# Scores of four groups in four row tiles of TensorE, and the maxima of the first attention subtracted by GpSimd

### What does this kernel compute?

```python
# layer 0: 32 query heads of 8, 8 key heads
scores = einsum('bkgld,bksd->bkgls', q, k) * scale + mask
out = einsum('bkgls,bksd->bkgld', softmax(scores), v)
...
# layer 3, self and cross: 16 heads of 16
scores = einsum('bhqd,bhkd->bhqk', q, k) / sqrt(16)
scores = scores * mask - 10000.0 * (1.0 - mask)
out = einsum('bhqk,bhkd->bhqd', softmax(scores), v)
```

### Which lines change?

The 128 rows are cut in four tiles of 32, and the keys are masked within a tile only (four heads of 8, or two of 16). The queries are no longer copied or masked: each tile multiplies its own 32 rows of queries and keys and writes to a bank of its own, so a round of four products (eight of half the width in layer 3) gives the scores of four groups. Score banks go from two to four. The scale goes into the eviction of the queries (their bias is scaled ahead). In layer 0 GpSimd subtracts the maxima from the masked scores and ScalarE takes one exponent 512 wide; in layer 3 GpSimd adds the shift that VectorE added, and the four exponents stay. The loop over pairs of sequences is written out in full, and GpSimd splits six parts of the next stage's weights in rounds 4 to 9 of layer 0, which it did after its staging before.

```diff
+    TILES, ROWS = 4, 32
     NG = heads // 4
-    CG = NG // KC
-    BODY = 2 * NG
+    RPS = NG // TILES
+    ROUNDS = B * RPS
+    GROUPS = B * NG
+    SHARE = ROWS // hd
     W = hd + 1
-    LT, LP = 3, 4
-
-    LN, LO, LH, LW, LA = LP + NG, LP + NG, LP + NG + 1, LP + NG + 2, LP + NG + 3
+    NM = 6 if multiply else 8
...
-        keys = sb(name + "_keys", [P, 2, KC, 4, S])
-        qs = sb(name + "_qs", [P, 2, KC, CG, S])
+        group_mask = sb(name + "_group_mask", [P, SHARE])
+        keys = sb(name + "_keys", [P, 2, KC, SHARE, S])
...
+        SB, TB, OB = env.bank[0:4], env.bank[4:6], env.bank[6:8]
...
+            def add_shift(g):
+                b = g // NG if per_sequence else 0
+                pool.wait_ge(masked_done, g + 1)
+                pool.tensor_tensor(masked[:, g % NM, :, :], masked[:, g % NM, :, :],
+                                   shift[:, b, :].unsqueeze(1).to_broadcast([P, 4, S]), ALU.add)\
+                    .then_inc(shifted, 1)
...
+            def subtract_max(g):
+                pool.wait_ge(max_done, g + 1)
+                pool.tensor_tensor(masked[:, g % NM, :, :], masked[:, g % NM, :, :],
+                                   nmax[:, g % NM, :].unsqueeze(2).to_broadcast([P, 4, S]), ALU.add)\
+                    .then_inc(shifted, 1)
...
+            for r in range(ROUNDS):
+                for j in range(TILES):
+                    if multiply:
+                        add_shift(4 * r + j)
+                    else:
+                        subtract_max(4 * r + j)
+                if r == 1:
+                    before.pool_bias(pool)
+                if r % RPS == RPS - 1 and r // RPS + 2 < B:
+                    stage(r // RPS + 2)
+                if pool_after and 4 <= r < 4 + PairWeights.FIRST_PARTS:
+                    pool_after(pool, r - 4)
+                if norm_after and r == last_round(4) + 4:
+                    norm_after.pool_rstd(pool)
...
-                    pe.matmul(SB[s % 2][:, :], qs[:, par, c, i, :], keys[:, par, c, :, :], start=True, stop=True)\
-                        .then_inc(scores_up, 1)
...
+            def scores(r):
+                b, c0 = divmod(r, RPS)
+                pe.wait_ge(staged, KC * (b + 1))
+                wait(pe, masked_done, 4 * r)
+                chunks = [c0] if RPS > 1 else range(KC)
+                n = SHARE * S
+                for i, c in enumerate(chunks):
+                    for j in range(TILES):
+                        rows = slice(ROWS * j, ROWS * (j + 1))
+                        mm = pe.matmul(SB[j][:, i * n:(i + 1) * n], q_all[rows, c, b * S:(b + 1) * S],
+                                       keys[rows, b % 2, c, :, :], start=True, stop=True)
+                        if i == len(chunks) - 1:
+                            mm.then_inc(scores_up[j], 1)
+
+            def turn(g):
+                pe.wait_ge(exp_done, g + 1)
+                bank_free(pe, "probs", g)
+                for h in range(4):
+                    mm = pe.transpose(bank_of["probs", g][:, h * S:(h + 1) * S], probs[:, g % 4, h, :],
+                                      env.ident[:, :])
+                mm.then_inc(turned, 1)
...
+            scores(0)
+            for s in range(LAST_STEP + 1):
+                if s % 4 == 0 and s // 4 + 1 < ROUNDS:
+                    scores(s // 4 + 1)
+                if before.deferred and s < before.STEPS:
+                    before.pe_deferred(pe, s)
+                if s < GROUPS:
+                    turn(s)
+                if s == first_pv:
+                    before.pe_deferred(pe, before.STEPS)
+                    for g in range(s):
+                        values(g)
+                elif first_pv < s <= GROUPS:
+                    values(s - 1)
...
+            def exponents(g):
+                if multiply:
+                    act.wait_ge(max_done, g + 1)
                     wait(act, turned, g - 3)
                     for h in range(4):
-                        ins = act.activation(probs[:, s % 4, h, :], masked[:, s % 4, h, :], ACT.Exp,
-                                             bias=nmax[:, s % 4, h:h + 1])
-                    ins.then_inc(exp_done, 1)
-                    if isinstance(seq0, int):
-                        before.act_deferred(act, s)
-
-            def norm_ahead(s):
-                if s == LP - 1 and ahead:
-                    ahead.act_evacuate(act, 0)
+                        ins = act.activation(probs[:, g % 4, h, :], masked[:, g % NM, h, :], ACT.Exp,
+                                             bias=nmax[:, g % NM, h:h + 1])
+                else:
+                    act.wait_ge(shifted, g + 1)
+                    wait(act, turned, g - 3)
+                    ins = act.activation(probs[:, g % 4, :, :], masked[:, g % NM, :, :], ACT.Exp)
+                ins.then_inc(exp_done, 1)
+
+            def evict_probs(g):
+                act.wait_ge(turned, g + 1)
+                wait(act, pv_done, g - 3)
+                act.activation(probsT[:, g % 4, :], bank_of["probs", g][:, :], ACT.Copy).then_inc(turned_out, 1)
...
-                    dve.scalar_tensor_tensor(masked[:, s % 4, :, :],
-                                             SB[s % 2][:, :].rearrange("p (h n) -> p h n", n=S), scale,
-                                             mask[:, bass.ds(b, 1), :].to_broadcast([P, 4, S]),
-                                             ALU.mult, ALU.mult if multiply else ALU.add)\
-                        .then_inc(masked_done, 1)
-                    wait(dve, masked_done, g + 1)
-                    if multiply:
-                        dve.tensor_tensor(masked[:, s % 4, :, :], masked[:, s % 4, :, :],
-                                          shift[:, bass.ds(b, 1), :].to_broadcast([P, 4, S]), ALU.add)\
-                            .then_inc(shifted, 1)
-                        wait(dve, shifted, g + 1)
-                    dve.tensor_reduce(nmax[:, s % 4, :], masked[:, s % 4, :, :], X, ALU.max, negate=True)\
-                        .then_inc(max_done, 1)
...
+            def apply_mask(g):
+                r, j = divmod(g, TILES)
+                b = g // NG if per_sequence else 0
+                dve.wait_ge(scores_up[j], r + 1)
+                wait(dve, exp_done, g - NM + 1)
+                dve.tensor_tensor(masked[:, g % NM, :, :], SB[j][:, :].rearrange("p (h n) -> p h n", n=S),
+                                  mask[:, b, :].unsqueeze(1).to_broadcast([P, 4, S]),
+                                  ALU.mult if multiply else ALU.add).then_inc(masked_done, 1)
+
+            def maximum(g):
+                dve.wait_ge(shifted if multiply else masked_done, g + 1)
+                dve.tensor_reduce(nmax[:, g % NM, :], masked[:, g % NM, :, :], X, ALU.max, negate=True)\
+                    .then_inc(max_done, 1)
...
+            for r in range(ROUNDS + 3):
+                if r < ROUNDS:
+                    g = 4 * r
+                    apply_mask(g)
+                    apply_mask(g + 1)
+                    maximum(g)
+                    apply_mask(g + 2)
+                    maximum(g + 1)
+                    apply_mask(g + 3)
+                    maximum(g + 2)
+                    maximum(g + 3)
+                for b in range(B):
+                    if last_round(b) + 3 == r:
+                        add_out(b)
+                    if last_round(b) + 1 == r:
+                        normalise(b)
...
```

More of the change, by code:

```diff
@@ L39, with __init__ @@
 class Product:
-    def __init__(self, lhs, rhs, n, out, bias, weights, half, normed):
+    def __init__(self, lhs, rhs, n, out, bias, weights, half, normed, scale=1.0):
         self.lhs, self.rhs, self.n, self.out, self.bias = lhs, rhs, n, out, bias
-        self.weights, self.half, self.normed = weights, half, normed
+        self.weights, self.half, self.normed, self.scale = weights, half, normed, scale
 def make_env(nc, ctx):
@@ L120 @@
 KV_HEADS, GROUP, HD0 = 8, 4, 8
+HD3 = 16
 def place_rows():
@@ L344, in _ @@
             dve.tensor_scalar(inv[:, 0:1], env.col("L1_xattn_bn_var"), 1e-5, None, ALU.add).then_inc(bn, 1)
+            dve.tensor_scalar(env.bq_scaled["a0"][:, :], env.col("L0_xattn_bq"), float(HD0) ** -0.5, None, ALU.mult)
             for n in range(KC * NHALF):
@@ L535, in __init__, with feature_products @@
         self.done = None
-def feature_products(env, w, normed, out, bias):
+def feature_products(env, w, normed, out, bias, scale=1.0):
     jobs = []
@@ L548, in feature_products @@
                 rhs=[(a_hi[:, c, cols], a_lo[:, c, cols]) for c in range(KC)],
-                n=HALF, out=out[:, f, cols], bias=bias[:, f:f + 1], weights=w, half=half, normed=normed))
+                n=HALF, out=out[:, f, cols], bias=bias[:, f:f + 1], weights=w, half=half, normed=normed,
+                scale=scale))
     return jobs
@@ L688, in run @@
                 else:
-                    ins = act.activation(job.out, src, ACT.Identity, bias=job.bias)
```

(187 more changed lines are left out.)

48 lines of the change are left out of this document (7 added, 41 removed).

### What did one profiled run look like?

One profiled execution on the slowest core, in us unless ns is written; L12 is line 12 of the kernel. 1 busy time (PEld: TensorE's weight loads), 2 busy tenths in 40 slices (PEclk: granted clock), 3 DMA queues, 4 the chain that ended last, 5 costly groups with the idle time before them and its releaser, 6 DMA issues. The chain is left out here.

```text
span 1165.6 us, 21705 instructions
## 1 busy us (share of the span) xinstructions
PE 1083.5 (93%) x6789; PEld 920.9 (79%) x6789; DVE 735.3 (63%) x1806; ACT 596.9 (51%) x1742; POOL 312.2 (27%) x375
## 2 busy tenths in 40 slices
PE   6999999889999999979999999987987998799989
PEld 5777777769999999858999999975965777577768
DVE  3366666755666666674555666587636994679683
ACT  2588786445445554424555555533235773467541
POOL 1421250531122222222211222006143311523070
PEclk9899999889999999989999999997988996779789
DMA  3600000210011111001010100004000000000001
GB/s 102 166 24 1 0 0 1 82 37 10 28 37 36 36 36 36 21 18 37 11 38 28 36 9 0 0 1 165 1 1 1 1 0 1 1 1 0 1 1 37
DMA packets 30562, 30.24 MB, mean 26 GB/s; under 512 B 2955, under 2 KB 29478, under 8 KB 30502
## 3 DMA queue, kind: packets, MB, share of 16 engines
q1 hardware_dynamic: 29158, 28.34, 7.9%
q10 hardware_dynamic: 1344, 1.15, 0.3%
HBM read 28.43 MB, written 1.05 MB: 25 GB/s over the span
## 5 line engine op out<-in xcount | busy, mean ns | idle before, releaser
L1444 ACT ACTIVATE la_probs<-bank,la_nmax 128x129 f32<-128x129 f32 x256 | 92.1, 365 | 227.0 <-DVE la_nmax L1524 227.0
L1532 DVE COPY la_probsT<-bank 128x256 f32<-128x256 f32 x128 | 53.8, 420 | 155.7 <-PE bank L1337 155.7
L1227 POOL CAST la_wo_hi<-la_wo_raw 128x512 fp32r<-128x512 f32 x16 | 10.3, 646 | 347.6 <-PE bank L89 347.4
L939 ACT ACTIVATE a_probs<-a_masked,a_nmax 128x128 f32<-128x128 f32 x256 | 81.8, 390 | 25.4 <-DVE a_nmax L1012 25.3
L87 PE MATMUL bank<-la_wo_hi,la_o_lo 128*128 128x256 f32 x256 | 83.1, 325 | 1.2 <-DVE x L1555 1.2
L1350 PE MATMUL bank<-la_probsT,la_v 128*128 128x128 f32 x512 | 80.5, 280 | 3.3 <-DVE la_o_lo L1548 2.7
L1540 DVE TENSOR_SCALAR la_probs_n<-la_probs,la_rinv 128x129 f32<-128x129 f32 x256 | 79.9, 355 | 4.5
L1323 PE MATMUL bank<-la_kT,la_qT 128*128 128x130 f32 x512 | 78.9, 276 | 1.9 <-ACT la_qT L1428 1.0
L87 PE MATMUL bank<-la_w_hi,ctx_lo 128*128 128x256 f32 x256 | 72.8, 284 | 1.7 <-ACT la_v L1435 1.7
L1350 PEld LDWEIGHTS bank<-la_probsT,la_v 128*128 128x128 f32 x512 | 68.0, 193 | 7.3 <-issue 7.0
L1323 PEld LDWEIGHTS bank<-la_kT,la_qT 128*128 128x128 f32 x512 | 67.8, 190 | 6.2 <-issue 5.9
(11 more groups left out here) (327 smaller groups left out, 3200.9 us busy)
## 6 DMA issues: line engine op xcount, KB each, us to landing
la_w_raw<-in_L_xattn_wq SPq DMA_DIRECT2D x16, 256.0 KB, 2.7
la_w_raw<-in_L_xattn_wk SPq DMA_DIRECT2D x16, 256.0 KB, 3.2
la_w_raw<-in_L_xattn_wv SPq DMA_DIRECT2D x16, 256.0 KB, 3.5
la_wo_raw<-in_L_xattn_wo SPq DMA_DIRECT2D x16, 256.0 KB, 2.9
L_xattn_w_fc<-in_L_xattn_w_fc SPq DMA_DIRECT2D x2, 1024.0 KB, 11.3
L_xattn_w<-in_L_xattn_w SPq DMA_DIRECT2D x2, 1024.0 KB, 9.9
ctx_tok<-in_ctx ACTq DMA_DIRECT2D x1, 1024.0 KB, 7.9
x<-in_x SPq DMA_DIRECT2D x1, 1024.0 KB, 6.6
```

The source lines that it names most:

```text
L939: ins = act.activation(probs[:, s % 4, h, :], masked[:, s % 4, h, :], ACT.Exp, bias=nmax[:, s % 4, h:h + 1])
L1444: ins = act.activation(probs[:, b % 2, h, 0:S + 1], SB[b % 2][:, h * T:h * T + S + 1], ACT.Exp, bias=nmax[:, b % 2, h:h + 1], accum_out=de ...
L1532: dve.tensor_copy(probsT[:, (b - LT) % 2, :], TB[:, 0:2 * S]).then_inc(turned_out, 1)
```

### How long did it take before?

| what | value |
|---|---|
| median time of three runs | 1151.87 us |
| span of the profiled execution | 1165.6 us |
| busy TensorE / VectorE / ScalarE / GpSimd | 1083.5 / 735.3 / 596.9 / 312.2 us |
| first attention (51.5 to 198 us): busy VectorE / ScalarE / GpSimd | 97.42 / 117.24 / 41.35 us |
| self attention of layer 3 (873 to 965 us): busy TensorE / ScalarE | 84.01 / 61.87 us, granted clock 0.96 |
| four exponents of a group, back to back | 1.28 us |
| split of one weight part by GpSimd (cast, subtraction) | 0.61 and 1.27 us |
| bias added to x by GpSimd (2048 wide) | 4.52 us |

### What happened to the run time?

The edit cost 3.6% of the run time.

The kernel takes 1195.96 us (median of 4 runs, 1185.49 to 1221.08) against 1152.34 us before (4 runs, 1147.47 to 1167.56): 1.0364 times as long, 95% interval 1.0299 to 1.0429. It became slower.

The account below looks back on a forecast made before the run. TensorE was taken to set the pace in the first attention, ScalarE after the change in the two last; 32 us plus 9 us each, together 50 us saved, gave 1102 us, range 1070 to 1132.

Parts of the forecast that it names:

- Scores cheaper by 0.6 us per group: First attention: four groups' score products, run side by side in row tiles, take 1.2 to 1.5 us in place of 3.8.
- A TensorE period near 1.6 us, 64 times 0.6 us saved, 32 us kept: First attention: TensorE's 2.19 us per group falls near 1.6; 64 groups save 38 us, of which 32 are kept.
- The way to the other side: Three attentions: row tiles run serially, or half clock makes 1.6 us over 3, time about 1185 us; slower 0.08.
- GpSimd would keep up, with some loss: First attention: GpSimd needs about 1.3 us per group, 1.04 for the subtraction; weight splits and longer chain cost some gain.
- Layer 3 to gain 9 us for each attention: Two last attentions: pace passes to ScalarE at about 2.05 us a group against 2.7 to 2.9; 9 us kept each.

### Why was the prediction wrong?

**The main cause.** The change takes wide products (scores on all 128 rows, 512 columns wide) out of TensorE's stream, and TensorE is then granted 0.68, 0.73 and 0.71 of full speed on average in the three attentions, where it had 1.00, 0.96 and 0.87. The clock moves between its two levels, 2.4 and 1.2 GHz: in stretches of the changed kernel of transposes, value products 9 columns wide, score products on 32 rows and one output product it is at the lower one although TensorE is busy without a gap (8.00 of 8.00 us at a clock of 0.50). There one group's transposes and value products take 2.45 us in place of 1.29. The mix does not fix the level: from 84 to 92 us the same kinds of products, less the output product, ran at 1.00, and each rise of the clock in the first attention came right behind a round of score products. Two runs show that the clock is the cause. With four products of 128 rows and 224 columns added ahead of each group, some 61 us of extra work whose results nobody reads, the clock of the first attention rose to 0.94 and the kernel took 1171.61 us, where the middle one of the change's comparable runs took 1193.34. With the scores made again by products of 128 rows, one ahead of each group, and all the rest of the change kept, the clock was 0.95 to 0.98 and the kernel took 1154.8 us, no different from before (0.9964 times as long, interval 0.9916 to 1.0012).

**Scores cheaper by 0.6 us per group: right.** The prediction took 1.2 to 1.5 us for four score products in row tiles in place of 3.8 us; they take 1.07 us where the clock is full, 3.5 times less than the 3.76 us of four in a row. The Trainium skill gives 3.07 times for four row tiles of 512 columns (TensorE: Matmul & The Clock Gate, Measured speedup vs the span model); the trace agrees in kind and gives somewhat more.

**A TensorE period near 1.6 us, 64 times 0.6 us saved, 32 us kept: the step that failed.** The period is right at full clock (1.29 us and a quarter of 1.07 us make 1.56). The sum then took the full clock as given, because the rows before showed 1.00 in the first attention, and did not ask which instructions had kept it there. Those were the score products, 0.94 us in every 2.19 us. At half clock a group takes 2.45 us and about 0.5 us for its share of the scores, near 3 us, and the first attention became 157 us long in place of 145, where some 113 had been forecast. As an estimate, the run with added products less its 61 us of extra work gives 1111 us: the sum of the prediction, 1102 us, is about what the change would be worth if the clock stayed. That takes all the added work to lie on TensorE's path, and no run measured the change at full clock throughout.

**The way to the other side was named, with too small a chance.** The prediction said that TensorE, waiting between groups, could be granted the lower clock for long stretches, with a time of about 1185 us; it gave slower 8 in 100. The direction was right, and 1195.96 us is near that time, but how 1185 comes about was not worked out, so the nearness is in part luck. The reason was only half right. Waiting is not needed: seven of the eight falls of the clock in the first attention came while TensorE was busy. The Trainium skill says that products in transpose mode do not count as busy for the clock in the way other products do (TensorE: Matmul & The Clock Gate, PE-mode transpose). The stretch of transposes and narrow products at 0.50 agrees with that, but no run here separates the transposes from the value products, so it is not shown.

**Rows and place both matter.** With the score products on 128 rows again but still four in a row per round, the clock in the first attention was 0.88 and the kernel took 1228.83 us, against 0.98 and 1154.8 us with one ahead of each group: in one round of its trace the clock was down after the 5.1 us between two bursts, and the output product there took 1.80 us in place of 1.11. The added products bunched sixteen per round gave 0.87 and 1201.68 us, against 0.94 and 1171.61 us when spread. In both pairs part of the difference in time is TensorE waiting and not the clock (18 of 66 us, and 16 of 39, over the three attentions). And products of the same 224 columns on 32 rows, spread over all groups, left the clock at 0.53 and the kernel at 1364.89 us. The change does both at once: it takes the score products to 32 rows, and it needs four groups' scores in one place. Which of the two weighs more is open, since no run spreads the scores and keeps the row tiles.

**GpSimd would keep up, with some loss: right.** Its subtraction takes 1.04 us as forecast, the wide exponent 0.62 us, and ScalarE waited 10.8 us for GpSimd in 140 us but 56.7 us for transposes. With GpSimd's part undone alone and the row tiles kept the kernel took 1218.9 us, and with GpSimd's part kept and the row tiles undone and spread 1154.8 us, so that part is not the cause.

**Layer 3 to gain 9 us for each attention: not seen.** The two took 89 us each after 87 and 92 in the profiled executions. The prediction took ScalarE to set the pace there, at 2.05 us a group; ScalarE was busy for 59 and 58 of the 89 us and TensorE for 82 and 81, at a clock of 0.73 and 0.71, so it was not ScalarE that held them. VectorE was relieved as forecast, by 26 and 28 us. With the score products on 128 rows and spread, at 0.98 and 0.95, the two took 80 and 79 us.

### What carries over to other kernels?

Before taking a wide product out of a stream of transposes and narrow products, ask whether it is what holds TensorE's clock, and price the rest of the stream at the lower clock as well. Read the granted clock by stretch, first thing, in the profile after: an engine busy throughout at 0.50 beside idle neighbours points to it. If wide products are to stay, one ahead of each group held the clock here (0.98 in the first attention), and four in a row did not (0.88).

### What did the runs show of the hardware that was not expected?

- Adding 61 us of TensorE work made the kernel 22 us faster (1171.61 against 1193.34 us).
- Products on 32 rows did not hold the clock as those on 128 did: with the same columns added, the clock of the first attention was 0.53 against 0.94.
- The same number of wide products gave a clock of 0.94 when spread and 0.87 when bunched.
